# Norm statistics and norm scaling placed apart, masks placed before splits, first tiles reordered

**Trace summary.** One profiled execution on the slowest core, in us unless ns is written; L12 is line 12 of the kernel. 1 busy time (PEld: TensorE's weight loads), 2 busy tenths in 40 slices (PEclk: granted clock), 3 DMA queues, 4 the chain that ended last, 5 costly groups with the idle time before them and its releaser, 6 DMA issues.

```text
span 2927.5 us, 53370 instructions; the slowest of 8 cores (2918.9 to 2927.5 us)
## 1 busy us (share of the span) xinstructions
PE 2663.2 (91%) x19607; PEld 1799.4 (61%) x19752; DVE 1276.7 (44%) x2150; ACT 1116.0 (38%) x1351; POOL 402.5 (14%) x317
## 2 busy tenths in 40 slices
PE   6889999999999999998248699999999999999998
PEld 5577777777777777776225355555555555555555
DVE  3443334443433333443344444455444445544443
ACT  3555454555545545455323222222222222222222
POOL 0122222222222222222000000000000000000000
PEclk9989999999999999999578799999999999999999
DMA  5200000001000000000232111110101111100100
GB/s 147 80 9 30 30 30 30 30 30 30 30 9 23 30 30 30 30 16 16 94 122 87 36 44 37 44 44 30 43 23 44 37 44 44 44 30 30 37 23 30
DMA packets 36018, 119.00 MB, mean 41 GB/s; under 512 B 7600, under 2 KB 7856, under 8 KB 35760
## 3 DMA queue, kind: packets, MB, share of 16 engines
q1 hardware_dynamic: 35760, 115.56, 11.9%
HBM read 81.47 MB, written 34.08 MB: 39 GB/s over the span
## 4 chain that ended last, share of the span: by engine, by line
PE 75%; ACT 9%; DVE 8%; issue 3%; DMA 2%; POOL 2%; DVEq 0%; ACTq 0%; SPq 0%; POOLq 0%
PE ps L229 42%; PE ps L246 27%; DVE st L279 2%; PE ps L568 2%; PE ps L266 1%; ACT gb L442 1%; ACT gb L437 1%; PE ps L387 1%; PE ps L832 1%; DVE A_l L519 1%; POOL aa L284 1%; ACT xt L372 1%; DVE Ax_l L541 1%; ACT A_h L517 1%; ACT L442 1%
## 5 line engine op out<-in xcount | busy, mean ns | idle before, releaser
L246 PE MATMUL ps<-lnh,wqh 128*128 128x256 bf16 x960 | 274.1, 285 | 57.4 <-ACT qs L413 57.4
L246 PE MATMUL ps<-xk_h,wk2h 128*128 128x256 bf16 x1024 | 280.0, 273 | 17.4 <-DVE xk_l L859 17.4
L246 PE MATMUL ps<-xk_l,wk2h 128*128 128x256 bf16 x1024 | 280.0, 273 | 0.0
L246 PE MATMUL ps<-xk_h,wk2l 128*128 128x256 bf16 x1024 | 279.9, 273 | 0.0
L246 PE MATMUL ps<-lnl,wqh 128*128 128x256 bf16 x960 | 274.5, 286 | 0.0
L246 PE MATMUL ps<-lnh,wql 128*128 128x256 bf16 x960 | 274.2, 286 | 0.0
L246 PE MATMUL ps<-lnh,wkh 128*128 128x256 bf16 x960 | 262.9, 274 | 3.5 <-DVE lnl L397 3.5
L246 PE MATMUL ps<-lnl,wkh 128*128 128x256 bf16 x960 | 262.9, 274 | 0.0
L246 PE MATMUL ps<-lnh,wkl 128*128 128x256 bf16 x960 | 262.8, 274 | 0.0
L229 PE MATMUL ps<-wol,o_h 128*128 128x512 bf16 x528 | 202.2, 383 | 41.3 <-DVE wol L194 40.4
L284 POOL TENSOR_TENSOR aa<-v,mhalf 128x1 f32<-128x1 f32 x98 | 53.7, 548 | 1224.9 <-DVE v L282 1224.9
(11 more groups left out here) (165 smaller groups left out, 5573.2 us busy)
## 6 DMA issues: line engine op xcount, KB each, us to landing
xt<-xN SPq DMA_DIRECT2D x16, 1024.0 KB, 6.3
x<-xN SPq DMA_DIRECT2D x16, 1024.0 KB, 5.1
outN<-x SPq DMA_DIRECT2D x32, 512.0 KB, 2.9
oh_scr<-os_h SPq DMA_DIRECT2D x16, 512.0 KB, 6.8
ol_scr<-os_l SPq DMA_DIRECT2D x16, 512.0 KB, 7.7
o_h<-oh_scr SPq DMA_DIRECT2D x16, 512.0 KB, 3.6
o_l<-ol_scr SPq DMA_DIRECT2D x16, 512.0 KB, 4.5
wst<-wkT SPq DMA_DIRECT2D x8, 512.0 KB, 9.1
```

The lines of the kernel that those rows point to most:

```text
L246: last=last: e.matmul(bank[:, os], wo[:, ci, ds], xo[:, ci, ts], start=first, stop=last),
```

**Timings so far.**

| what | value |
|---|---|
| median of 3 runs | 2933.22 us (2931.2 to 2934.44) |
| profiled execution, its own time | 2929.15 us |
| its span on the slowest core | 2927.5 us |
| PE busy over the span | 2663.2 us (91%) |
| VectorE, ScalarE, GpSimd busy | 1276.7, 1116.0, 402.5 us |
| 300 to 380 us: PE busy of 80, granted clock | 75.87 us, 0.98 |
| 140 to 170 us: PE busy of 30, granted clock | 25.84 us, 0.83 |
| 170 to 200 us: PE busy of 30, granted clock | 21.15 us, 0.83 |
| chain that ended last, share of PE | 75% |

**Computes.**

```python
def attn(x):                                # x is already layer-normed
    q = silu(x @ Wq.T); f = sigmoid(x @ Wk.T); log_f = log_sigmoid(f)
    k = 1.0 - f; v = x @ Wv.T
    # per head: S = exp(log_f)[:, None] * S + k[:, None] * v[None, :];  o = q @ S
    out = gla_scan(q, k, v, log_f)
    return rmsnorm(out, norm_w) @ Wo.T
def ffn(x):
    xr = mu_r * x + (1 - mu_r) * x_prev;  xk = mu_k * x + (1 - mu_k) * x_prev
    return sigmoid(xr @ W_r.T) * (relu(xk @ W_k.T) ** 2 @ W_v.T)
x = x + layernorm(attn(layernorm(x)))
x = x + layernorm(ffn(layernorm(x)))
```

**Change tried.**

`ln_x` is divided into `ln_stats` (mean, variance and the factors, on VectorE and GpSimd) and `ln_apply` (the scaling, on ScalarE). In the loop the statistics of tile p+1 come right after the k projection of tile p, and the scaling after the first two q groups. In `gla_scores` both masks come ahead of both low parts. Ahead of the loop the order changes: the first tile of x is loaded before the constants, all three statistics of the first tiles come before their scalings, weight splits come further ahead of evictions, two chunks are prepared before the v projection, and tile 0 has own buffers for its normed input.

```diff
-    def ln_x(p):
-        at["ln"] = [None, None]
+    ln_ab = {}
+    def ln_stats(p):
         for j in half_of(p):
             xj = x_of(p, j)
-            evb = norm_cols(j, [xj[:, 0:512], xj[:, 512:1024]], [[at["x_ld"]]] * 2)
-            evn = sop(lambda e, j=j, xj=xj: e.activation(
-                out=xj, in_=xj, func=AF.Identity, scale=aa[:, j:j + 1],
-                bias=bb[:, j:j + 1]), evb, at["x_ld"])
...
+            k = j if p else 4
+            ln_ab[p, j] = norm_cols(k, [xj[:, 0:512], xj[:, 512:1024]], [[at["x_ld"]]] * 2)
+    def ln_apply(p):
+        for j in half_of(p):
+            xj = x_of(p, j)
+            k = j if p else 4
+            evn = sop(lambda e, k=k, xj=xj: e.activation(
+                out=xj, in_=xj, func=AF.Identity, scale=aa[:, k:k + 1],
+                bias=bb[:, k:k + 1]), ln_ab[p, j])
...
@@ gla_scores
             evh = sop(lambda e, g4=g4, bank=bank: e.activation(
                 out=A_h[:, g4, :], in_=bank[:], func=AF.Copy), evm, *at["A"])
+            got.append((i, bank, evh))
+        for g4, (i, bank, evh) in enumerate(got):
             evl = vop(lambda e, g4=g4, bank=bank: e.tensor_tensor(
                 A_l[:, g4, :], bank[:], A_h[:, g4, :], ALU.subtract), evh)
@@ ahead of the loop
     load_x(0)
-    ld0 = at["x_ld"]
+    ln_stats(0)
     load_x(1)
-    ld1 = at["x_ld"]
+    for dst, src in ((ident, identv), (mask4, mask4v), (nw, nwv), (mur, murv), (muk, mukv)):
+        dma(dst[:], src, "LC")
+    ev_c = ev("LC")
     for _ in range(len(slots)):
         fetch()
-    at["x_ld"] = ld0
-    ln_x(0)
+    ln_stats(1)
+    ln_apply(0)
+    ln_apply(1)
     turn_x(0)
-    at["x_ld"] = ld1
-    ln_x(1)
     turn_x(1)
-    split("wk", *range(8))
-    split("wq", 0, 1)
+    split("wk", 0, 1, 2)
     load_x(2)
+    split("wk", 3, 4, 5, 6, 7)
+    split("wq", 0, 1, 2)
+    ln_stats(2)
+    split("wq", 3)
     for (p, bl), (i, bank, evt) in zip(wide, abreast(
             [feat_parts(p, bl, wA["wkh"], wA["wkl"]) for p, bl in wide],
             lambda ci: split_ev["wk"][ci])):
         put_k(p, i, in_bank(bank, p), evt, slice(bl[0], bl[-1] + 1))
-    split("wq", 2)
+    split("wq", 4, 5, 6, 7)
     gate(0)
-    split("wq", 3)
+    split("wv", 0)
     gate(1)
-    split("wq", 4, 5, 6, 7)
-    split("wv", 0, 1)
+    split("wv", 1, 2)
+    ln_apply(2)
+    split("wv", 3, 4, 5)
...
-    split("wv", 2)
+    split("wv", 6, 7)
...
     scan(0, 1)
-    split("wv", 3)
-    ln_x(2)
-    split("wv", 4, 5)
+    turn_x(2)
+    load_x(3)
     scan(1, 0)
-    split("wv", 6, 7)
...
     prep(0, 1)
+    prep(1, 0)
+    scan(1, 1)
     wv_jobs = [(p, j, half) for p, j in ((0, 1), (1, 0), (1, 1)) for half in range(2)]
...
-    turn_x(2)
-    load_x(3)
     gla_scores(0, 1)
-    prep(1, 0)
-    scan(1, 1)
     prep(1, 1)
@@ the loop over p
         k_tile(p)
...
+        if p + 1 < nt:
+            ln_stats(p + 1)
         if p == 2:
             gla_out(0, 1)
         gate(p)
         gla_scores(p - 1, 0)
...
-        if p + 1 < nt:
-            ln_x(p + 1)
         q_job(p, 0)
         q_job(p, 1)
+        if p + 1 < nt:
+            ln_apply(p + 1)
         scan(p, 0)
         gla_out(p - 1, 0)
         gla_scores(p - 1, 1)
```

More of the change, by code:

```diff
@@ L158, in dma @@
         return op("sync", lambda e: e.dma_start(out=out, in_=in_), wait=waits, inc=[(sem, 16)])
-    for dst, src in ((ident, identv), (mask4, mask4v), (nw, nwv), (mur, murv), (muk, mukv)):
-        dma(dst[:], src, "LC")
-    ev_c = ev("LC")
     for t, val in ((onescb, 1.0), (b_p44, MSH), (b_m44, -MSH), (mhalf, -0.5)):
@@ L326, in build_program @@
         slots.append(sb(early, "wst3", [128, D], F32)[:])
+        with ExitStack() as first:
+            xt0 = sb(first, "xt0", [128, 1, D], F32)
         kf0 = sb(early, "kf0", [128, H, CH], F32)
@@ L329, in build_program @@
         gb0 = sb(early, "gb0", [128, H, CH], F32)
-        xt0 = sb(early, "xt0", [128, 1, D], F32)
+        lnh0 = sb(early, "lnh_0", [128, NCH, CH], BF16)
+        lnl0 = sb(early, "lnl_0", [128, NCH, CH], BF16)
     kx_h = sb(ctxA, "kx_h", [128, 3, H, CH], BF16)
@@ L356, in own, with ln_of @@
         return kf, qs, gb, slice(0, TILE) if j is None else slice(j * CH, (j + 1) * CH)
+    def ln_of(p, j=None):
+        if p == 0:
+            return lnh0, lnl0, slice(0, CH)
+        js = slice(0, TILE) if j is None else slice(j * CH, (j + 1) * CH)
+        return lnh[p % 2], lnl[p % 2], js
     def x_of(p, j):
@@ L365, in load_x, with turn_x @@
             at["x_ld"] = dma(xt[:], xNc[:, 2 * p - 1:2 * p + 1, :], "LX", *at["xt"])
-    def ln_x(p):
-        at["ln"] = [None, None]
+    ln_ab = {}
+    def ln_stats(p):
         for j in half_of(p):
             xj = x_of(p, j)
-            evb = norm_cols(j, [xj[:, 0:512], xj[:, 512:1024]], [[at["x_ld"]]] * 2)
-            evn = sop(lambda e, j=j, xj=xj: e.activation(
-                out=xj, in_=xj, func=AF.Identity, scale=aa[:, j:j + 1],
-                bias=bb[:, j:j + 1]), evb, at["x_ld"])
[L375 to L379, removed]
+            k = j if p else 4
+            ln_ab[p, j] = norm_cols(k, [xj[:, 0:512], xj[:, 512:1024]], [[at["x_ld"]]] * 2)
+    def ln_apply(p):
         for j in half_of(p):
             xj = x_of(p, j)
-            js = slice(j * 128, (j + 1) * 128)
+            k = j if p else 4
+            evn = sop(lambda e, k=k, xj=xj: e.activation(
+                out=xj, in_=xj, func=AF.Identity, scale=aa[:, k:k + 1],
+                bias=bb[:, k:k + 1]), ln_ab[p, j])
+            ab_free[k] = [evn]
+            ln_ab[p, j] = evn
+    def turn_x(p):
+        for j in half_of(p):
+            xj = x_of(p, j)
+            dh, dl, js = ln_of(p, j)
+            free = at["lnT"][p % 2] if p else []
             for g in range(2):
@@ L389, in turn_x @@
                         ident[:]),
-                       wait=[at["ln"][j], ev_c] + ring_free[i] if b == 0 else (),
+                       wait=[ln_ab[p, j], ev_c] + ring_free[i] if b == 0 else (),
                        inc=[("T", 1)] if b == 3 else ())
@@ L393, in turn_x @@
                 b3 = bank[:].rearrange("p (c n) -> p c n", n=128)
[L394 to L398, removed]
+                evh = sop(lambda e, g=g, js=js, dh=dh, b3=b3: e.activation(
+                    out=dh[:, 4 * g:4 * g + 4, js], in_=b3, func=AF.Copy), evt, *free)
+                evl = vop(lambda e, g=g, js=js, dh=dh, dl=dl, b3=b3: e.tensor_tensor(
+                    dl[:, 4 * g:4 * g + 4, js], b3, dh[:, 4 * g:4 * g + 4, js],
                     ALU.subtract), evh)
                 ring_free[i] = [evl]
-        if p > 0:
+        if p == 0:
+            at["kf0"] = [evt]
+        else:
             at["xt"] = [evt]
@@ L407, in put_k @@
         ck[p]["kf"] = sop(lambda e: e.activation(out=kp[:, blocks, fs], in_=bank,
-                                                 func=AF.Sigmoid), evt, *at["kf"])
+                                                 func=AF.Sigmoid), evt,
+                          *at["kf" if p else "kf0"])
         ring_free[i] = [ck[p]["kf"]]
@@ L426, in put_v @@
         ck[p][f"v{j}"] = evl
-        at["lnT"][p % 2] = [evt]
+        if p:
+            at["lnT"][p % 2] = [evt]
     def k_tile(p):
-        pp, ts = p % 2, span_of(p)
+        xh, xl, ts = ln_of(p)
         for i2 in range(4):
-            got = feat_job(wA["wkh"], wA["wkl"], lnh[pp], lnl[pp], i2, ts, ck[p]["lnT"])
+            got = feat_job(wA["wkh"], wA["wkl"], xh, xl, i2, ts, ck[p]["lnT"])
             put_k(p, *got, slice(2 * i2, 2 * i2 + 2))
@@ L444, in q_job @@
     def q_job(p, i2):
-        pp, ts = p % 2, span_of(p)
-        got = feat_job(wA["wqh"], wA["wql"], lnh[pp], lnl[pp], i2, ts)
+        xh, xl, ts = ln_of(p)
+        got = feat_job(wA["wqh"], wA["wql"], xh, xl, i2, ts)
         put_q(p, *got, slice(2 * i2, 2 * i2 + 2))
@@ L503, in gla_scores @@
         c = ck[p]
+        got = []
         for g4 in range(2):
@@ L641, in feat_parts @@
                  tuple(lambda ci, t=t, b=b: t[:, ci, b * 128:(b + 1) * 128] for t in (wh, wl)),
-                 tuple(lambda ci, t=t: t[:, ci, ts] for t in (lnh[pp], lnl[pp])))
+                 tuple(lambda ci, t=t: t[:, ci, ts] for t in (xh, xl)))
                 for n, b in enumerate(blocks)], [ck[p]["lnT"]]
     def tok_parts(p, j, half, wh, wl):
-        pp, js, hs = p % 2, slice(j * 128, (j + 1) * 128), slice(half * 512, (half + 1) * 512)
+        xh, xl, js = ln_of(p, j)
+        hs = slice(half * 512, (half + 1) * 512)
         return [(slice(0, 512),
-                 tuple(lambda ci, t=t: t[:, ci, js] for t in (lnh[pp], lnl[pp])),
+                 tuple(lambda ci, t=t: t[:, ci, js] for t in (xh, xl)),
                  tuple(lambda ci, t=t: t[:, ci, hs] for t in (wh, wl)))], []
@@ L684, in build_program @@
         put_q(p, i, in_bank(bank, p), evt, slice(bl[0], bl[-1] + 1))
-    split("wv", 2)
+    split("wv", 6, 7)
+    at["kx"][1] = at["kx"][2] = [ev for evs in slot_ev[2:] for ev in evs]
+    del slots[2:]
     scan(0, 1)
```

(11 more changed lines are left out.)

**Effect.** Run time went down by 3.6%.

The changed kernel took 0.964 of the time of the kernel before (95% interval 0.9559 to 0.9722), beside 2932.2 us for the kernel before; the two executions that the ratio rests on took 2813.0 and 2840.6 us. The ratio leaves out executions in which a whole die ran at a lower clock, and its interval is wide because in the profiled execution, the one of 2840.6 us, cores 6 and 7 were granted only 0.81 for a stretch of some 150 us. The ratio stands for the mean of the two; on cores that kept their clock the gain is larger, 2927.5 to 2810.8 us (a ratio of 0.960) on core 4.

What follows compares the result with a forecast made beforehand. The prediction took PE to bound stage A, with almost all its loop idle time in one wait. Its terms, 53 + 24 + 15 = 92 us, gave 2841 us, with 2815 to 2875 us in 8 of 10 cases.

Steps and rivals of the forecast that it cites:

- this wait: Stage A loop: a q group's wait for its bank until ScalarE's earlier silu is done, 13 times, should vanish: 53 us.
- The matmuls after the wait: Loop: 96 matmuls after the wait run slower as granted clock falls; about 1.8 us a tile in 13 tiles, 24 us.
- The first tiles: Ahead of the loop and tile 2: 6 us from norms and turns, 9 from two preparations moved earlier; 15 us in the sum.
- norms and turns that are less serial: Ahead of the loop, two tiles: of 24.1 us that PE waited for scalings, 6 us counted on.
- the preparations moved ahead of the v projection: Two preparations moved earlier free ScalarE for tile 2, with its 5.8 us k eviction wait and low clock: 9 us from both.
- The masks: Mask order in the scores: lies off the path, gains nothing.
- The way to the other side: Slower, near 2980 us, chance 0.04: weight splits stall first tiles some 15 us; scalings move and lengthen the loop's wait at outputs.

**Why the prediction was right, and where it was too small.**

**The main cause.** Two thirds of the gain, 79.0 of 116.7 us on a core with full clock, lie in tiles 3 to 15 and come from one wait that is gone. In each tile a q group waited some 4.1 us for a bank. The bank was held until ScalarE had run a silu, and the silu stood in ScalarE's queue behind two scalings of the next tile, whose factors VectorE and GpSimd were still computing. With the loop's placement changed and nothing else (statistics behind the k projection, scaling behind two q groups), these 13 tiles went from 1060.7 to 981.7 us and the kernel from 2931.1 to some 2843 us, ratio 0.9701 (0.9682 to 0.9721). The prediction named this wait and said that it would vanish, 53 us; no wait of PE is left in these tiles. It put the first silu some 5 us before its bank is wanted; in the trace after, the silu ends 7 us before.

ScalarE's order is the heart of it. The Trainium skill, "Perfetto Trace Analysis", section "Tensor Engine Instruction (MATMUL, LD_WEIGHTS)", states in a remark that ScalarE, VectorE and GpSimd execute strictly first in, first out. The traces agree: before, the table load of a ready silu began at 205.05 us, 0.18 us after a scaling had ended, although PE had finished its q group by 198 us:

```profile
203.62 1.24 ACT L372 ACTIVATE xt<-xt,bb,aa 128x1024 f32<-128x1024 f32 x1 [2.27 <-DVE bb L298]
205.05 1.28 ACT L413 ACT_TABLE_LOAD   x1 [0.18 <-ACT xt L372]
206.34 0.60 ACT L413 ACTIVATE qs<-ps 128x512 f32<-128x512 f32 x1
```

**The matmuls after the wait.** The prediction added 24 us because the 96 matmuls after the wait ran at a lower granted clock. It was right: in tiles 3 to 15 the 13 stretches of 96 matmuls took 161.8 us before and 13 times 10.48 us after, 25.6 us less. The size came out well by some luck. The two rows that it cites, 12.31 and 10.64 us, differ by 1.67 us, which gives 22 us for 13 tiles rather than 24; and the 10.64 is the only one of the 13 that lost next to nothing, the others took 12.3 to 13.1 us. The windows view of the kernel before shows it on one tile, first the stretch of the wait, then the 96 matmuls, then the next stretch:

```profile
690.00:694.60 4.60, 0.68 (x13) 0.51 (x10) 3.05 (x9) 3.12 (x3) 0.55 (x1) 1.00 0.01 2
694.60:707.00 12.40, 12.36 (x105) 10.47 (x106) 6.48 (x11) 5.97 (x10) 0.00 (x0) 0.86 0.01 1
707.00:717.00 10.00, 9.95 (x102) 7.06 (x100) 6.21 (x13) 5.51 (x10) 0.55 (x1) 1.00 0.43 102
```

PE had paused for 3.96 us; in the 12.4 us behind it the granted clock was 0.86 on average. From 694.9 to 698.2 us the matmuls start 0.21 us apart, afterwards 0.11 us: the first is the level of 1.2 GHz, the second that of 2.4 GHz. A mean of 0.86 over 12.4 us is 1.7 us lost, close to the 1.8 us by which 12.31 exceeds 10.48. The Trainium skill, "TensorE: Matmul & The Clock Gate", section "What's actually happening", states that the clock is gated between these two levels by how busy the engine has been, and this trace agrees with it. After the change the clock of core 4 is 1.00 from 300 to 380 us, where it was 0.98 before.

Wait and clock together were forecast at 77 us; 79.0 us were measured in tiles 3 to 15. The two numbers do not cover the same waits: the 13 of the forecast are those up to 1250 us, tile 2 among them and tile 15 not. In all there were 14 (57.4 us), and with the 4.6 us that tile 2 gained when the loop's placement alone was changed the loop's part comes to 83.6 us.

**The reason was narrower than told.** The prediction reasoned with both moves together, statistics early and scaling late. Less is nearly enough: with the statistics early and the scaling left in front of the silus the ratio was 0.9703, the same as with both; with the whole norm moved behind the q groups it was 0.9728, with 0.4 us of new waiting a tile at the outputs. The scaling alone moved late, with the statistics left in place, was not tried. What cost time was a queue entry that was not ready standing ahead of one that was.

**The first tiles: the term that was mis-sized.** The prediction counted on 15 us here, 6 from norms and turns that are less serial and 9 from the preparations moved ahead of the v projection. Measured were 33.1 us: 15.0 up to the k projection of tile 2, and 18.1 in tile 2, of which some 4.6 belong to the loop's wait. This term accounts for most of the distance between the 2841 us forecast and the 2813.0 us of the execution in which no core lost clock, which is just below the stated range of 2815 to 2875 us. That the profiled execution took 2840.6 us, almost the forecast, is luck: it comes from two cores at 0.81, which the prediction had no term for.

- The first k matmul came 7.6 us earlier (33.4 to 25.8 us), close to the 6 forecast. Another 7.4 us were won from there to tile 2. With one preparation and its scan put back behind the v projection only 1.0 of them was lost (tile 2 began at 133.8 us instead of 132.8). The traces show that a wait of 3.5 us for the turned input, ahead of the first k matmul of tile 2, is gone, and 0.4 us for a bank is left there; which of the other moves gave how much was not tried.
- In tile 2 the prediction looked at one wait of 5.8 us and at a stretch of low clock. It speaks of two preparations moved ahead of the v projection; the change moves only one there, with the scan behind it, and the other stood there before. The preparations kept ScalarE from the k evictions until 178.7 us before, until 164.5 us with the one put back, and until 152.9 us with the whole change. The first k eviction before and after:

```profile
178.72 0.60 ACT L407 ACTIVATE kf<-ps 128x512 f32<-128x512 f32 x1
...
152.91 0.60 ACT L422 ACTIVATE kf<-ps 128x512 f32<-128x512 f32 x1
```

  Putting the preparation and its scan back lengthened tile 2 from 79.0 to 91.0 us, with a wait of 7.6 us and a clock of 0.77 instead of 1.00 from 150 to 180 us. So this place alone is worth 12 us, more than the 9 forecast. All waits inside tile 2 fell from 12.8 to 1.6 us, the loop's wait of 3.9 us among them.

**The masks.** The prediction gave them nothing. That holds in the loop, where 13 tiles take 981.7 us with either order of masks and low parts. In tile 2 and behind the last tile, where PE has little other work to fill in, the old order costs 1.5 and 2.4 us in one trace of each.

**The way to the other side** did not come about. The prediction would have been wrong if weight splits ahead of evictions had stalled the first tiles, and if the scalings had moved the loop's wait to the output groups. Weight splits ahead of evictions stalled nothing: PE ran the k and q projections of the first tiles without a pause, one piece of 64.9 us in the chain that ended last on core 4. And the scalings ahead of the output evictions made no wait.

**What to carry to other kernels.**

In an engine that works in program order, look for the entry that is not ready standing ahead of one that is: the wait is charged to the second, but the cure is the place of the first. Issue long chains over several engines early, where their first engine is idle, or put the chain behind what others wait for; here either was enough or nearly so. When a wait of PE is removed, add what the clock loses behind it: here 4.1 us of waiting brought 2.0 us more in slow matmuls.

Prologues deserve the same accounting as loops: add up all waits and all low clock of the stretch, not the one longest row.

**What the runs showed of the hardware that was not expected.**

In the profiled execution of the changed kernel cores 6 and 7 ran at a mean granted clock of 0.81 from about 165 to 325 us with PE busy for nearly all of it, and ended 23 to 33 us after the other six; cores 4 and 5 of the same die kept 1.00. The Trainium skill, "TensorE: Matmul & The Clock Gate", section "Seeing it yourself", describes a limiter that puts a whole die at 13/16 of its clock (0.8125) under dense load of several cores. The level agrees with the 0.81 here, the reach in this execution does not: two cores of a die had it and two did not.

The same thing came back on cores 2 and 3. With the old order of masks one execution took 2839.0 us because these two needed 2837.4 and 2834.5 us and the other six 2810.0 to 2818.3; with one preparation put back two executions took some 2844 us in the same way. The mean granted clock of these two cores was 0.961 to 0.962 over the run, as it was 0.961 and 0.963 on cores 6 and 7 here. So two executions of one kernel can differ by 20 to 30 us from this alone. Why it strikes two cores in some executions and none in others was not found out.
